# Unread products of ones ahead of four waits of TensorE, two folding pieces two turns earlier, and one query product moved between two scores

### What is the reference?

```python
x = _layernorm(x + _L0_attn_ref(x, ...))            # linear attention, 16 heads, elu + 1
x = _layernorm(x + _L0_xattn_ref(ctx_512, x, ...))  # two graph attention layers, softmax over neighbours
x = _layernorm(x + _L0_ffn_ref(x, ...))             # SwiGLU with ternary weights
x = _layernorm(x + _L1_attn_ref(x, ...))            # causal attention, 16 heads, rotary
x = _layernorm(x + _L1_xattn_ref(x, ctx_512, ...))  # latent attention
x = _layernorm(x + _L1_ffn_ref(x, ...))             # 8 experts, top 2

# latent attention, per head h
q_r = ((hidden_q @ Wq.T)_h @ w_kc_q_h) @ W_qr_h
k_r = kv_rope @ W_kr_h
attn = softmax(q_r @ k_r.T)
out = ((attn @ kv_rope) @ w_kc_kv_h.T) @ Wo.T
```

### What was edited?

`keep_busy(n, b)` is new: it claims a bank and multiplies the 128 x 128 tile of ones by itself n times into it. Nothing reads the result. It is called ahead of the first projection (9 products), in stage D's turns 0 and 1 (3 and 10), and in stage E's turn 0 (5). Two folding pieces go from turns 64 and 65 of stage B to turns 62 and 63. In stage E's turn 0 the query product of graph 1, pair 0 is issued between scores(0) and scores(1), not behind scores(1). Each engine other than TensorE keeps its order.

```diff
@@ -70,7 +70,7 @@
-         55: (1, "b", 3, 5), 60: (1, "c", 0, 7), 61: (1, "c", 1, 7), 64: (1, "c", 2, 0), 65: (1, "c", 3, 0)}
+         55: (1, "b", 3, 5), 60: (1, "c", 0, 7), 61: (1, "c", 1, 7), 62: (1, "c", 2, 0), 63: (1, "c", 3, 0)}
@@ -355,6 +355,12 @@
                     pe.wait_ge(s_, v_)
                 freed[b] = freed_by
                 return bank[b]
+
+            def keep_busy(n, b_):
+
+                ps = claim(b_)
+                for _ in range(n):
+                    pe.matmul(ps[:, 0:P], ones[:], ones[:], start=True, stop=True)
@@ -744,6 +750,8 @@
                 for k in range(DP * B + 5):
                     b, i = k // DP, k % DP
                     T = 2 * b + 2
+                    if k < 2:
+                        keep_busy(3 + 7 * k, 5)
                     if k + 1 < DP * B:
                         scores(k + 1)
@@ -864,9 +872,11 @@
                     if k == 0:
                         pe.wait_ge(kvt_done, 2)
                         scores(0)
+                        latent_queries(1, 0, 7)
+                        keep_busy(5, 6)
                     if k + 1 < PAIRS:
                         scores(k + 1)
-                    for o, (b, m) in enumerate(LATENTS.get(k, ())):
+                    for o, (b, m) in enumerate(LATENTS.get(k, ()) if k else ()):
                         latent_queries(b, m, 7, o * S)
@@ -929,6 +939,7 @@
             pe.wait_ge(consts_ready, 1)
+            keep_busy(9, 7)
             project_queries(0)
```

### What does the profiler show before the change?

How to read it: one execution, slowest core, us unless ns; L and a number is a source line. 1 busy time by engine, 2 the same in 40 slices (tenths; PEclk the granted TensorE clock), 3 DMA queues, 4 the chain that set the end, 5 groups by cost and what they waited for, 6 DMA issues and landing times.

```text
span 660.6 us, 13403 instructions
## 1 busy us (share of the span) xinstructions
PE 596.9 (90%) x4374; PEld 476.9 (72%) x4374; DVE 477.9 (72%) x1492; ACT 401.5 (61%) x1192; POOL 289.5 (44%) x484
## 2 busy tenths in 40 slices
PE   6998879999889997879888799999999999999994
PEld 2676657878667675555767677887777888888883
DVE  2788998777958768696786787878786775555556
ACT  2387788979943558897985546655555654333221
POOL 1626676757732004463974744443463224221002
PEclk9999789999989998999989899999999999999997
DMA  8700003411040032000000000000001111000001
GB/s 243 256 2 2 1 2 89 159 42 65 1 160 1 0 111 82 0 2 1 1 2 1 3 1 1 2 1 1 3 1 49 49 49 49 0 1 1 1 0 64
DMA packets 7689, 24.82 MB, mean 38 GB/s; under 512 B 2141, under 2 KB 3101, under 8 KB 7005
## 3 DMA queue, kind: packets, MB, share of 16 engines
q1 hardware_dynamic: 7621, 23.97, 11.1%
HBM read 22.92 MB, written 1.05 MB: 36 GB/s over the span
## 4 chain that ended last, share of the span: by engine, by line
PE 61%; DVE 18%; ACT 12%; issue 7%; POOL 1%; DMA 1%; DVEq 0%; POOLq 0%; SPq 0%; ACTq 0%
PE bank L913 13%; PE bank L360 9%; PE bank L926 6%; PE bank L840 4%; PE bank L800 3%; PE bank L816 3%; DVE A L1463 3%; ACT A L1193 3%; PE bank L856 3%; DVE A L1472 2%; PE bank L401 2%; PE bank L667 2%; PE bank L585 2%; ACT A L1059 2%; DVE stat L1333 1%
## 5 line engine op out<-in xcount | busy, mean ns | idle before, releaser
L360 PE MATMUL bank<-ident,A 128*128 128x128 f32 x864 | 125.4, 284 | 20.6 <-POOL A L1929 8.2
L360 PEld LDWEIGHTS bank<-ident,A 128*128 128x128 f32 x864 | 100.4, 146 | 39.8 <-POOL A L1929 15.4
L1929 POOL TENSOR_SCALAR A<-A 128x256 f32<-128x256 f32 x128 | 82.8, 658 | 46.8 <-DVE A L1454 45.6
L1215 ACT ACTIVATE A<-bank,A 128x256 f32<-128x256 f32 x128 | 58.9, 472 | 52.4 <-DVE A L1705 52.3
L1952 POOL TENSOR_SCALAR A<-A 128x256 f32<-128x256 f32 x128 | 59.0, 479 | 70.6 <-DVE A L1699 70.3
L1952 POOL TENSOR_SCALAR A<-A,sum_d 128x128 f32<-128x128 f32 (+1 forms) x128 | 58.7, 476 | 52.6 <-DVE sum_d L1665 52.5
L913 PE MATMUL bank<-RF 128*128 128x512 f32 x288 | 67.7, 390 | 0.0
L1059 ACT ACTIVATE A<-A 128x256 f32<-128x256 f32 x128 | 63.5, 501 | 0.0
L1267 ACT ACTIVATE A<-bank 128x512 f32<-128x512 f32 x32 | 19.0, 598 | 69.8 <-PE bank L913 69.8
L913 PEld LDWEIGHTS bank<-RF 128*128 128x128 f32 x288 | 53.3, 188 | 10.6
L1793 DVE TENSOR_TENSOR A<-A,bank 128x512 f32<-128x512 f32 x32 | 21.9, 688 | 53.0 <-ACT A L1267 28.0
(11 more groups left out here) (186 smaller groups left out, 1475.2 us busy)
## 6 DMA issues: line engine op xcount, KB each, us to landing
MW<-moe_dram SPq DMA_DIRECT2D x8, 768.0 KB, 4.4
MW<-ffn_dram SPq DMA_DIRECT2D x3, 768.0 KB, 18.2
MW<-m_q_dram SPq DMA_DIRECT2D x2, 1024.0 KB, 7.1
MW<-m_o_dram SPq DMA_DIRECT2D x1, 2048.0 KB, 9.2
MW<-m_kcq_dram SPq DMA_DIRECT2D x2, 768.0 KB, 6.8
XT<-x_t_dram SPq DMA_DIRECT2D x2, 512.0 KB, 5.8
X<-x_dram SPq DMA_DIRECT2D x1, 1024.0 KB, 15.4
WEa<-c_sel_dram SPq DMA_DIRECT2D x1, 832.0 KB
```

The costliest lines, as they stand in the source:

```text
L360: return pe.transpose(dst, src, ident[:])
L1215: last = act.activation(pe_[:, n % 6, s * S:(s + 1) * S], bank[n % 3][:, s * S:(s + 1) * S], ACT.Exp, bias=nmax_e[:, n % 6, s:s + 1], accu ...
L1929: last = pool.tensor_scalar(w, w, sum_b[:, n % 4, s:s + 1], 1.0, ALU.mult, ALU.mult)
```

### How fast was the old version?

| what | value |
|---|---|
| time, median of 3 runs | 662.87 us (662.45 to 664.56) |
| the profiled execution | 662.46 us, of which the span shown is 660.6 us |
| TensorE matmuls (PE) busy | 596.9 us (90%) |
| VectorE (DVE) busy | 477.9 us (72%) |
| ScalarE (ACT) busy | 401.5 us (61%) |
| GpSimd (POOL) busy | 289.5 us (44%) |
| chain that ended last | PE 61%, DVE 18%, ACT 12%, issue 7% |
| memset of `ones` on GpSimd | begins at 1.25 us, takes 0.20 us |
| granted TensorE clock, 0 to 70 us | 1.00 in every 5 us |
| the same, 180 to 190 us | 0.76, 0.90 |
| the same, 250 to 260 us | 0.93, 0.73 |
| the same, 365 to 375 us | 0.69, 0.97 |

### Faster or slower?

The kernel needs nearly the same time, 0.26% less.

The changed kernel takes 662.0 us (median of 20 runs, 659.26 to 664.73), the kernel before 663.67 us beside it (20 runs, 661.77 to 666.71). The ratio is 0.9974, 95% interval 0.9963 to 0.9985: 1.7 us less. The ratios given here are estimates from all the runs of a pair of kernels and need not equal the quotient of the two medians beside them.

The account below looks back on a forecast made before the run. TensorE was taken to bound most of the kernel (90% busy), though each change acts where it waits. The terms -1.6 - 1.0 - 0.2 + 2.5 sum to -0.3 us, giving 662.4 us, range 660.0 to 664.6.

Parts of the forecast that it names:

- Latent attention: Stage E, turn 0: moved query product waits for bank 7, scores(1) about 5 us later, scores(2) about 2.5 us: +2.5 us.
- Stage B: Late stage B: turns behind the two moved folding pieces also wait for GpSimd, so about one piece is won: -1.0 us.
- Start: First query projection: nine products of ones end its half speed as the weights land by about 5.4 us: -1.6 us.
- Causal attention: Stage D: 3 and 10 products of ones fit two waits, clock stays up, ScalarE carries the chain from 254 us: -0.2 us.
- The way to end slower: Engines absorb start and stage B gains, stage E's delay grows to 4 us and stays: 665.5 us; slower by over 0.3%: 0.12.

### Why the time moved so little, and where the prediction held and missed

The forecast was 662.4 us within 660.0 to 664.6 and no change beyond 0.3%; measured were 662.0 us and 0.26% less. It was made of four terms, -1.6, -1.0, -0.2 and +2.5 us. The sum came near by luck: errors of opposite sign met. Below, a lead is by how many us a row of VectorE stands earlier in a profile than the same row in the profile before.

The main cause of the outcome is two effects nearly as large as each other. Moving the two folding pieces two turns earlier made the kernel faster: alone it gave 660.46 us against 663.99 (ratio 0.9949). Putting latent attention's query product of graph 1, pair 0 and five products of ones between its first two scores made it slower: alone it gave 668.14 us against 663.68 (ratio 1.0052). With only the latter undone the changed kernel took 658.91 us against 663.99, ratio 0.9933, so this one part gave away more than half of what the rest had won.

**Latent attention: wait right, path too short, size too small (+2.5 forecast, 3.7 measured in two profiles).** The forecast said that the moved product claims bank 7, that VectorE frees the bank only late, and that scores(1) now queue behind it in TensorE's fixed order. The trace shows this: the product waits 3.89 us `<-DVE RD`, and scores(1) start 5.4 us later, counted from the start of the stage (366.17 plus the 4.69 us by which the stage began earlier, against 365.44). Scores(2) were forecast 2.5 us later, and are 2.7 us later. What failed is the step from there to the cost: it followed TensorE alone and took the delay of scores(2) for the whole. VectorE and ScalarE also run in fixed order, and there the maxima and the exponentials of scores(1) stand ahead of the copy of the next query product and of the maxima of scores(2). Without scores(1) they idled 4.06 and 5.46 us. About 1.3 us of the delay was slack, since before VectorE came to the maxima of scores(1) only at 367.73 us, 1.31 us after they were ready; 4.17 us remained on their exponentials and on the copy of the next query product, and 3.73 us on the maxima of scores(2) and on everything behind. The 0.44 us between the two are not owed to the new order: the changed kernel with this turn as it was gained the same 0.44 us there (lead 3.12 to 3.56 us), where the kernel before ran at a granted clock of 0.69 (365 to 370 us). Of the 4.17 us, 2.95 us are the order and 1.22 us the ones: with only those ones left out the lead fell by 2.95 us, and the kernel took 660.98 us against 663.99.

**Stage B: too small (-1.0 forecast, -2.15 measured in all four profiles with the move).** The forecast counted one of the two pieces, because the turns behind also wait for GpSimd. They hardly did: before, GpSimd was through with its last normalization at 185.15 us (the row at 184.22, 0.93 us long), and TensorE came to the last turn at 188.25.

```profile
184.22 0.93 POOL L1929 TENSOR_SCALAR A<-A 128x256 f32<-128x256 f32 x2
```

In the changed kernel one turn, at 181.39 us, still waits 0.26 us for GpSimd. Both pieces (1.13 and 1.04 us in the chain of the kernel before) ran between the turns, and they now fill two waits of TensorE; and the stretch of low clock that followed those waits (0.76 at 180 to 185 us) is gone as well. With the move alone the median fell by 3.5 us, but the 2.15 us lie within that interval (up to 0.997).

**Start: too large (-1.6 forecast, about -0.9 measured).** The forecast said that ones from 1.5 us on would bring the clock up before the weights land at 5.5 us. In the changed kernel's profile they ran at half speed to the end, and the first projection rose to full speed only at about 7.4 us; the lead at 40 us was 0.51 us in that profile and 0.66, 1.29 and 1.06 us in three others. At 182 us, where no other change shows yet, the four profiles with the ones lead the four without by 0.85 us on average; single profiles with and without overlap, so this is rough. The Trainium skill, page "TensorE: Matmul & The Clock Gate", Part 1, says that the number of slow products at a kernel's start varies from run to run and should not be fitted to one count. The traces agree: without ones the lead at 40 us varied too, from 0 to -1.94 us. With the ones at the start alone the kernel took 662.68 us against 663.68, ratio 0.9987 with an interval up to 1.0009.

**Causal attention: right in kind (-0.2 forecast, none measured).** The products of ones kept the clock at 1.00 where it had been 0.93 and 0.73 (250 to 260 us), and the time did not follow (663.96 us against 663.99 with them alone); ScalarE is busy 5.00 of 5 us from 255 us on.

The four parts measured alone come to 0.9949, 0.9987, 1.002 and 1.0052, together about 1.001 against 0.9974 measured for all; each interval is 0.4 to 0.6% wide, the four together some 0.5% either way, so this difference isn't explained and needs no cause. By the leads in the profiles the four come to -0.9 - 2.15 + 0 + 3.7 = about +0.7 us, where the time fell by 1.7 us; the changed kernel's own profile ended with a lead of 0.92 us, and 1.57 us of lead had come at 296 to 300 us, where the kernel before had a granted clock of 0.66 and the changed one 1.00.

The way to end slower that the forecast named had stage E's delay at 4 us, and that size came, but the gain of stage B was not absorbed: it stood to the end wherever stage E's turn was left as it was. The 665.5 us given for it do not follow from its terms either, since with both gains gone, the -0.2 us kept and 4 us lost the kernel before's 662.87 us become 666.7. Not tried was the query product between the scores in a bank that nobody still reads, which would tell the cost of the claim from that of the product itself.

### What carries over to other kernels?

A wait can be filled only with work that is ready in it: look up which semaphore the moved instruction itself waits for, and compare that row's end with the wait's. An instruction put ahead in one engine's fixed order delays all that the other engines do for the instruction behind it, so follow the delayed result through VectorE's and ScalarE's order too. Products that nobody reads are worth at most what full clock is worth on the chain, nothing where another engine sets the pace, and they cost up to their own length where the wait has ended (1.22 us of 2.03 us here).

### What did the runs show of the hardware?

- In the changed kernel's profile the granted clock was recorded as 1.00 in the first 10 us, while the same weight loads stood 0.85 us apart before about 7.4 us and 0.43 us apart after. At the start of this kernel the durations tell the clock and the record does not.
- 4.2 us of products on end, from 1.51 us, did not bring full speed in the changed kernel's profile. With the nine products at the start as the only change they took 3.93 us, and the projection behind them, from 5.93 us, ran at full speed, in 3.67 us against the 4.62 us of the changed kernel's timeline.
- Stretches of low clock lie elsewhere from one profile to the next in code that was not changed, and one that falls on the chain can be worth over a microsecond: the lead fell by 1.25 us between 40 and 60 us in the changed kernel, rose by 1.57 us at 296 to 300 us, and fell by 1.39 us at 182 to 189 us in the kernel with the ones at the start alone. The time goes with the mean granted clock: of 35 runs of the unchanged kernel, 4 at 0.965 took 667.8 us on average, 20 at 0.972 took 664.0 us, and 4 at 0.977 took 659.5 us. One profile's lead in such a stretch is no evidence for a change.
